# A selective scan beside a mixture of experts: both scans of a step ahead of both products with C on VectorE, tanh first on ScalarE, and a softplus spread over two steps

**Profiler page.** One profiled execution on the slowest core, in us unless ns is written; L12 is line 12 of the kernel. 1 busy time (PEld: TensorE's weight loads), 2 busy tenths in 40 slices (PEclk: granted clock), 3 DMA queues, 4 the chain that ended last, 5 costly groups with the idle time before them and its releaser, 6 DMA issues. The chain is left out here.

```text
span 199.0 us, 2790 instructions
## 1 busy us (share of the span) xinstructions
PE 187.0 (94%) x874; PEld 147.2 (74%) x874; DVE 180.2 (91%) x265; ACT 96.5 (49%) x155; POOL 158.2 (80%) x113
## 2 busy tenths in 40 slices
PE   7689989799999999999999999999799999998983
PEld 2337767576877888787878888888588888886772
DVE  1889999999999979998999999999699999999952
ACT  2499865763446953443435446444243434433110
POOL 1145899999587969999989898996998989996200
PEclk9999999999999999999999999999999999999999
DMA  5924945658763798999794949599838394823033
GB/s 179 344 76 162 392 162 147 170 143 182 192 121 105 128 297 219 297 319 244 192 255 151 250 142 242 154 253 254 165 92 214 112 212 111 201 44 71 3 105 105
DMA packets 17480, 35.86 MB, mean 180 GB/s; under 512 B 2105, under 2 KB 4474, under 8 KB 17466
## 3 DMA queue, kind: packets, MB, share of 16 engines
q1 hardware_dynamic: 14202, 25.73, 40.3%
q0 software_dynamic: 2720, 9.44, 25.4%
q10 hardware_dynamic: 544, 0.52, 0.8%
HBM read 24.80 MB, written 1.18 MB: 131 GB/s over the span
## 5 line engine op out<-in xcount | busy, mean ns | idle before, releaser
L683 DVE TENSOR_TENSOR_SCAN ps<-ps,bx 128x512 f32<-128x512 f32 x64 | 78.2, 1222 | 2.5 <-POOL bx L351 2.5
L351 POOL TENSOR_TENSOR bx<-u,bb 128x1024 f32<-128x1024 f32 x31 | 78.8, 2542 | 0.0
L516 ACT ACTIVATE ps<-delta,A 128x512 f32<-128x512 f32 x64 | 44.3, 692 | 69.0 <-DVE hc L692 67.7
L871 PE MATMUL ps<-w_r,hid 128*128 128x256 f32 (+1 forms) x272 | 64.8, 381 | 3.0 <-POOL hid L365 2.3
L871 PEld LDWEIGHTS ps<-w_r,hid 128*128 128x128 f32 (+1 forms) x272 | 50.9, 189 | 13.6 <-issue 6.0
L827 PE MATMUL ps<-xh,wg_h 128*128 128x512 f32 x132 | 56.7, 429 | 2.1 <-DVE ag L712 0.9
L365 POOL TENSOR_TENSOR hid<-ag,qs 128x512 f32<-128x512 f32 (+1 forms) x33 | 47.7, 1444 | 12.4 <-DVE ag L712 12.0
L827 PE MATMUL ps<-xl,wg_h 128*128 128x512 f32 x132 | 52.1, 395 | 0.0
L827 PE MATMUL ps<-xh,wg_l 128*128 128x512 f32 x132 | 52.1, 395 | 0.0
L692 DVE TENSOR_TENSOR hc<-ps,cc 128x512 f32<-128x512 f32 x64 | 44.2, 691 | 2.4 <-PE ps L879 0.2
L827 PEld LDWEIGHTS ps<-xh,wg_h 128*128 128x128 f32 x132 | 24.8, 188 | 9.7 <-issue 5.0
(11 more groups left out here) (75 smaller groups left out, 85.0 us busy)
## 6 DMA issues: line engine op xcount, KB each, us to landing
bb<-rows SPq DMA_DIRECT2D x32, 256.0 KB, 4.5
cc<-rows SPq DMA_DIRECT2D x32, 256.0 KB, 4.2
hc<-hc POOLq DMA_DIRECT2D x15, 512.0 KB, 5.8
w_r<-w SPq DMA_DIRECT2D x17, 384.0 KB, 5.8
hc<-soft POOLq DMA_DIRECT2D x2, 512.0 KB, 6.8
out<-xt SPq DMA_DIRECT2D x3, 256.0 KB, 2.2
xt<-x SPq DMA_DIRECT2D x1, 512.0 KB, 4.8
delta<-soft POOLq DMA_DIRECT2D x1, 512.0 KB, 6.2
```

The lines of the kernel that those rows point to most:

```text
L351: pool.tensor_tensor(bx[:, s % 2, :, :], u[:, :, tokens(b)], bs[:, None, :].to_broadcast([P, KC, L]), ALU.mult).then_inc(bx_ready, KC)
L516: act.activation(ps[:, DA + kc, :], delta[:, kc, tokens(b)], ACT.Exp, scale=A[:, kc * N + n:kc * N + n + 1]).then_inc(dA_ready, 1)
L683: dve.tensor_tensor_scan(ps[:, DA + kc, :], ps[:, DA + kc, :], bx[:, s % 2, kc, :], 0.0, ALU.mult, ALU.add).then_inc(scanned, 1)
L871: last = pe.matmul(acc(b)[:, j, :], units(hid, k)[:, j * P:(j + 1) * P], w_r[0:rows_used, m % WS, 2 * KC * P:], start=first and j % 2 == 0 ...
```

**Starting point.**

| what | value |
|---|---|
| median of 3 runs | 201.38 us (201.22 to 201.64) |
| profiled execution, its own time / span | 201.49 us / 199.0 us |
| PE busy | 187.0 us (94%) |
| DVE busy | 180.2 us (91%) |
| POOL busy | 158.2 us (80%) |
| ACT busy | 96.5 us (49%) |
| DVE waits for bx of POOL (L683) | 2.5 us, 2 times |
| DVE waits for tanh (L712) | 1.2 us, once |
| PE waits for hidden units of POOL (L871) | 2.3 us, 2 times |
| one DVE scan, 128x512 | 1222 ns, 64 of them |
| granted PE clock | 1.00 |

**Task.**

```
xn = layernorm(x)                                 # x: 2 x 512 x 256, float32
x_dbl = xn @ W_xproj.T                            # 64 columns for delta, 16 for B, 16 for C
delta = softplus(x_dbl[:, :, :64] @ W_dt.T + b_dt)
h = exp(delta * A[n]) * h + delta * B[n] * xn     # along 512 tokens, n = 0..15, for 256 channels
y = sum over n of h * C[n], + D * xn
ffn = top-2 of 8 experts (width 176) + a shared one (width 704), all silu(xn Wg) * (xn Wu) @ Wd
out = x + y + ffn
```

**Modification.** DVE does both scans of a step and then both products with C. ACT does tanh(k) ahead of both exponentials of step k, and the high part of a weight chunk behind them; one table switch, the Ln of batch 1's softplus, moves from k = 8 to k = 9. On POOL the add of that softplus and the product u of batch 1 move from k = 9 and 11 to k = 10 and 12, and the add of a pair that has to wait for the D * x term moves one k later (from k = 6 and 22 to k = 7 and 23).

```
--- before.py
+++ after.py
@@ -402,16 +402,18 @@
                     replicate(1)
                 if k < S:
                     drive(k)
+                if k - 3 in SKIP:
+                    add_pair((k - 3) // 2)
                 for m in range(3, CHUNKS):
                     if (m == k + 2 if m < WS else k == first_k(m) - 2):
                         low_w(m)
-                if k == 9:
+                if k == 10:
                     add_delta()
-                if k == 11:
+                if k == 12:
                     make_u()
                 if k - 1 in SKIP:
                     add_skip(SKIP.index(k - 1))
-                if k % 2 == 0 and k // 2 <= PAIRS:
+                if k % 2 == 0 and k // 2 <= PAIRS and k - 2 not in SKIP:
                     add_pair(k // 2 - 1)
                 hidden(k)
 
@@ -554,27 +556,25 @@
             high_w(3)
             normalise(TB, TB + 2)
             for k in range(1, NF):
+                tanh(k)
+                if k == 1:
+                    normalise(TB + 2, NT)
                 if k < S:
                     decay(k, 0)
                 if k == 7:
                     gates(1)
+                    take_z(0)
+                if k < S:
+                    decay(k, 1)
                 for m in range(WS, CHUNKS):
                     if first_k(m) - 2 == k:
                         high_w(m)
-                tanh(k)
-                if k == 1:
-                    normalise(TB + 2, NT)
-                if k == 4:
-                    turned_x(1)
-                if k == 7:
-                    take_z(0)
-                if k < S:
-                    decay(k, 1)
                 if k < 4:
                     high_w(k + 3)
                 if k + 1 in SKIP:
                     skip(SKIP.index(k + 1))
                 if k == 4:
+                    turned_x(1)
                     high_x(1)
                 if k == 5:
                     copy_proj()
@@ -584,6 +584,7 @@
                     take_z(1)
                 if k == 8:
                     soft_exp_both()
+                if k == 9:
                     soft_log_both()
                     act.preload_act_table_set("exp_and_others")
             act.wait_ge(y_final, 2 * NB)
@@ -757,8 +758,10 @@
                 if s < S:
                     for kc in range(KC):
                         scan(s, kc)
+                    for kc in range(KC):
                         weigh_h(s, kc)
-                        if k == 5:
+                    if k == 5:
+                        for kc in range(KC):
                             low_x(1, kc)
                 else:
                     finish(0)
```

More of the change, by code:

```diff
@@ L563, in _ @@
                         high_w(m)
[L564 to L572, removed]
                 if k < 4:
```

**Predicted.** The prediction took TensorE, 9.92 us for two steps, to set the pace, leaving its idle time and the tail to win: 1.2 + 0.4 + 1.0 - 0.5 = 2.1 to 2.5 us, from 201.4 to 199.0 us, between 197.4 and 200.7.

**After the run.** Slower: a run takes 3.8% more time than it did.

The changed kernel took 208.98 us (median of 4 runs, 208.5 to 210.47) against 201.51 us (201.22 to 201.93) for the kernel before on the same chip: ratio 1.0382, 95% interval 1.0322 to 1.0441. It is slower by 3.8%, where 199.0 us was forecast.

The account below looks back on a forecast made before the run.

Parts of the forecast that it names:

- the sum: Whole kernel: 1.2 + 0.4 + 1.0 - 0.5 = 2.1 to 2.5 us gained with some early gain; 201.4 becomes 199.0 us.
- tanh first costs nothing: ScalarE's order in a step: tanh ahead costs nothing, since both exponentials still fit before the next scan.
- The way to a slower kernel that it named: Late exponentials stall each step's first scan 0.1 to 0.2 us, GpSimd's moved work stalls TensorE 2 us: 202.5 us; slower: 0.09.
- Both scans ahead of both products: VectorE's step: two waits for fresh results go, about 0.08 us each; 4.92 becomes about 4.75 us, 5 us over 31 steps.
- TensorE takes over the pace: Main steps: TensorE's unchanged 9.92 us for two steps sets the pace, so most of VectorE's gain can't be cashed.
- The pair add that waits for the D * x term: GpSimd at k = 22: putting this add a step later gives back about 1.2 us of TensorE's idle time.
- The pile at k = 12: GpSimd has bx, a low part, u and a pair ahead of the hidden units, about 1 us later; costs TensorE perhaps 0.5.
- The tail: End of kernel: the silu of k = 30 comes some 0.8 us earlier, a shorter step 31 gives 0.2; together 1.0 us.
- the 0.4 us for small gaps: TensorE's small gaps elsewhere in the kernel: about 0.4 us to be won.

**Why the prediction was wrong.**

**The main cause.** The change also put the rounding of a weight chunk (wg_h, 0.61 us on ScalarE) behind tanh and both exponentials of its step. The tanh waits for TensorE's gate matmuls of that same step, so wg_h came at 4.3 us into the step instead of about 2.7 (109.22 against a step start of 104.96; 104.70 against 102.02 before). GpSimd takes wg_h in at the low part of the weights (wg_l), which stands ahead of the pair add (a DMA that sums two states' products), the hidden units and the next bx (the scan's input) in its program. At each even k from 12 to 28 it stood idle there, mostly for about 1.46 us and 12.1 us in all; VectorE then waited for bx and TensorE for the hidden units, and two steps took 10.79 us instead of about 9.9. With the rounding put ahead of tanh again, and everything else of the change kept, the kernel took 199.5 us instead of 209.0. With the rounding alone moved behind the exponentials in the kernel before, and nothing else changed, it took 209.41 us. With the rounding left late and only the low part moved behind the hidden units on GpSimd, it took 200.32 us.

**The step that failed** is a term that the sum did not have. The prediction priced GpSimd's moved work and the order of tanh and exponentials ("tanh first costs nothing"), but never the three moved lines of the weights, though the diff shows them. For ScalarE it asked only whether both exponentials still fit before the next scan, not who takes what stands behind them. The way to a slower kernel that it named, 202.5 us by exponentials that stall the scans, left them out too. GpSimd's slack was the other half of the miss. In a window of two steps of the kernel before, 10.03 us, it was busy for 9.23 us, which leaves 0.7 us to TensorE's 9.92; a wait of 1.46 us can't be hidden there. In the changed kernel its work and that one wait fill the period: 9.33 + 1.46 = 10.79. The windows (us, PE, PEld, DVE, ACT, POOL, clock, DMA share, GB/s) of the kernel before:

```profile
97.02:107.05 10.03, 10.03 (x52) 8.28 (x50) 9.89 (x14) 4.40 (x7) 9.23 (x7) 1.00 0.77 196
```

and of the changed kernel:

```profile
104.96:115.75 10.79, 10.18 (x50) 8.30 (x49) 9.34 (x12) 4.14 (x7) 9.33 (x7) 1.00 0.68 190
```

GpSimd's line is 92% full in the first and only 86% in the second, and yet it is what sets the second. The changed kernel's chain of the work that ended last goes through its hidden units and bx:

```profile
112.01 1.31 POOL hid L365
113.32 2.34 POOL bx L351
...
115.75 0.06 DVE ps L684
```

The chain does not name the late low part ahead of them here; that it is the root rests on the three kernels above.

The Trainium skill, page "PSUM — Partial Sum Buffer", section "Engine vs sequencer instructions", says that the queues of ScalarE, VectorE and GpSimd are strictly first in, first out. The traces agree: in the changed kernel the silu that the hidden units of that step need ended at 109.68, and they started at 111.74, behind the low part and the pair add.

**Both scans ahead of both products: right in kind, too small in size.** The prediction took 0.17 us off a VectorE step; it was 0.29 (4.92 to 4.63). The gain was priced from a product followed by an independent scan; in the changed kernel two independent scans in a row start 1.14 us apart, and the first product follows the second scan's start by 1.11, where in the kernel before a product that waits for its scan followed by 1.26.

**TensorE takes over the pace: right only without the main cause.** The prediction held that TensorE's 9.92 us for two steps would bind once VectorE is faster. In the changed kernel GpSimd bound them at 10.79. With the rounding put back ahead of tanh, TensorE was busy for 9.92 of 9.92 us, and VectorE waited for tanh instead, 8.4 us in the whole kernel.

**The pair add that waits for the D * x term: right only without the main cause.** Moving it a step later was to give back 1.2 us of TensorE in the window from 130 to 155 us. In the changed kernel the wait at k = 22 went, but TensorE waited 1.66 us at k = 24 for the transfer of that pair, and its idle time in the window rose from 1.18 to 2.25 us. With the rounding ahead of tanh it was 0.30 us (24.70 busy of 25). So TensorE got back 0.9 of the 1.2 us there. With the new orders of VectorE and ScalarE alone, and all of GpSimd's work and the rounding as before, GpSimd stood idle for 3.15 us at that add, TensorE for 2.11, and the median was 202.14 us, not to be told from before; its four runs at full clock took 200.44 to 200.78 us, 1.0 less than such runs of the kernel before.

**The pile at k = 12: the wrong mechanism for most of it.** The prediction put 0.5 us on hidden units that come late because GpSimd has more to do ahead of them. In the changed kernel TensorE waited 1.78 us for the hidden units there; part of that is again wg_h, for which GpSimd waited 1.71 us in that step. But it also waited 0.93 us for the transfer of a pair, and 2.40 us in the profiled execution with the rounding ahead of tanh, where no wait for the hidden units was left. GpSimd had issued that transfer at k = 10, ahead of the pile, at 74.9 us, right behind the add of the softplus that the change had moved there. It landed 11.3 us after its issue in the changed kernel and 12.8 us with the rounding ahead of tanh; in the kernel before and in the kernel with the new orders alone, where that add is still at k = 9, it took 9.3 us and TensorE did not wait. So the moved softplus add, or the DMA traffic that it met, costs more there than the pile. Which of the two was not tried.

**The tail: right.** The prediction gave it 1.0 us, 0.8 for a silu of k = 30 that comes earlier and 0.2 for a shorter step behind it. With the new orders alone, at full clock, that silu started at 176.47 us instead of 177.19, and the next up matmul that waits on VectorE started at 182.16 instead of 183.18: 1.02 us, with all that follows it unchanged. With the rounding ahead of tanh TensorE's gap there was the same (183.16 to 184.07).

**The sum.** Without the missing term it was 2.1 to 2.5 us, near the 2.2 us (201.74 to 199.5) that the kernel with the rounding ahead of tanh gained. That is partly luck: the tail and the pair add gave 1.0 and 0.9 us, but k = 12 cost more than 0.5 where it could be seen, and the 0.4 us for small gaps was read in no run.

**What to carry to other kernels.**

When operations are moved on an engine that is half idle, list for each moved one who takes its result, and what stands behind that taker in its own program: an input that comes 1.5 us later holds up everything after it. Compare the work per period of every engine with the period: one that is busy for 9.2 of 10.0 us has no room for a new wait of 1.5 us, whatever its share over the span. An operation whose inputs are long there goes ahead of one that waits for the current step, and an operation whose result is wanted late goes behind those that are wanted now.

**What the hardware showed that I had not expected.**

In the profiled execution of the kernel with the rounding ahead of tanh, TensorE was busy for only 1.6 of 4 us near k = 12 and its clock then fell (windows of 2 us: us, PE, PEld, DVE, ACT, POOL, clock, DMA share, GB/s):

```profile
84.00:86.00 2.00, 1.30 (x7) 0.80 (x5) 2.00 (x4) 1.40 (x3) 2.00 (x3) 1.00 1.01 303
86.00:88.00 2.00, 0.29 (x2) 0.30 (x3) 1.48 (x2) 0.00 (x0) 2.00 (x2) 0.98 1.04 394
88.00:90.00 2.00, 2.00 (x10) 1.90 (x9) 0.35 (x1) 0.00 (x0) 2.00 (x3) 0.50 1.08 403
90.00:92.00 2.00, 2.00 (x7) 1.58 (x7) 1.11 (x3) 0.00 (x0) 2.00 (x1) 0.67 1.05 265
```

The granted clock was 0.50, the 1.2 GHz level, right after a wait of 2.40 us for a transfer (PE L882, at 87.70); the first matmuls of up and of its next group then stood 1.42 us apart (89.17 and 90.59), against 0.79 at full clock. The profiled execution of the kernel with only the low part moved has the same: a wait of 2.36 us for that transfer, then a clock of 0.71 from 88 to 92 us. These two executions took 202.33 and 203.39 us at mean clocks of 0.985 and 0.986, against medians of 199.5 and 200.32. That such a dip explains the rest of the spread is not shown. The Trainium skill, page "TensorE: Matmul & The Clock Gate", Part 1, says that the clock is gated by how busy the engine has recently been, with 1.2 and 2.4 GHz as its two levels; this trace agrees, with the 0.50. In the changed kernel TensorE's two shorter waits in the same place, 0.93 and 1.78 us, brought no dip: its page shows 9 in every slice of the clock.
